# Attention: turning the probabilities in two 64-row halves of the array instead of whole 128-row blocks

## The diff under test

Each 128x128 block of probabilities is turned as two 64x128 pieces: rows 0 to 63 through the upper row half of the array into the first bank of `pair`, rows 64 to 127 through the lower half into the second, 64 columns each. A step has sixteen transposes for eight. A bank then holds all eight blocks for 64 of the rows, so TensorE waits once for both copies of the step before, both banks are finished at the end of the sixteen, and the two copies wait for all of them. `half_of(pair, t)` is bank t, `tile_of(t)` the rows of half t (F is 64, P is 128, NC is 8).

```diff
-    turned_columns = lambda c: slice((c % 2) * 2 * P + (c // 2 % 2) * P, (c % 2) * 2 * P + (c // 2 % 2) * P + P)
+    turned_columns = lambda c, t: slice((c % 2) * 2 * P + (c // 2 % 2) * P + t * F, (c % 2) * 2 * P + (c // 2 % 2) * P + (t + 1) * F)
...
-                for h in range(2):
-                    if q >= 1:
-                        pe.wait_ge(turned_read, 2 * (q - 1) + h + 1)
-                    for mc in range(h * G, (h + 1) * G):
-                        last = nc.tensor.transpose(k.pair[:, mc * P:(mc + 1) * P], a.probs[q % 3][:, mc * P:(mc + 1) * P], k.ident[:, :])
-                    last.then_inc(turned, 1)
+                if q >= 1:
+                    pe.wait_ge(turned_read, 2 * q)
+                for mc in range(NC):
+                    for t in range(2):
+                        last = nc.tensor.transpose(half_of(k.pair, t)[:, mc * F:(mc + 1) * F], a.probs[q % 3][tile_of(t), mc * P:(mc + 1) * P], k.ident[tile_of(t), tile_of(t)])
+                        if mc == NC - 1:
+                            last.then_inc(turned, 1)
...
-                turned_block = k.pair[:, :].rearrange("p (m n) -> p m n", n=P)
-                for h in range(2):
-                    act.wait_ge(turned, 2 * q + h + 1)
-                    nc.scalar.activation(a.probs_t[n % 2][:, h * G:(h + 1) * G, turned_columns(c)], turned_block[:, h * G:(h + 1) * G, :], ACT.Copy).then_inc(turned_read, 1)
+                act.wait_ge(turned, 2 * q + 2)
+                for t in range(2):
+                    nc.scalar.activation(a.probs_t[n % 2][:, :, turned_columns(c, t)], half_of(k.pair, t).rearrange("p (m n) -> p m n", n=F), ACT.Copy).then_inc(turned_read, 1)
```

## The computation

```python
def gat_layer(x, graph, W, b):
    h = x @ W
    s = jnp.einsum('bnd,bmd->bnm', h, h) * graph
    s = jnp.where(s == 0.0, NEG_INF, s)
    a = jax.nn.softmax(s, axis=2)
    return jnp.einsum('bnm,bmd->bnd', a, h) + b
heads = jax.vmap(lambda W, b: gat_layer(flow_x, graph, W, b))(Wh, bh)
x = jax.nn.leaky_relu(cat(heads), negative_slope=0.01)
out = gat_layer(x, graph, W_out, b_out)
return jax.nn.leaky_relu(out, negative_slope=0.01)
```

## Where the time went without the edit

| what | before |
|---|---|
| time, median of 3 runs (lowest to highest) | 500.92 us (499.17 to 518.12) |
| time of the profiled execution | 499.18 us |
| its span on the slowest core | 497.2 us |
| TensorE (PE) busy | 432.4 us, 87% |
| VectorE (DVE) busy | 376.3 us, 76% |
| ScalarE (ACT) busy | 282.2 us, 57% |
| transposes of the probabilities, PE L484, x576 | 78.0 us busy |
| copies of the turned blocks, ACT L658, x144 | 77.9 us busy, 593 ns each |
| exponentials, ACT L647, x72 | 82.9 us busy, 1151 ns each |

### One profiled run, no edit

How to read it: one execution, slowest core, us unless ns; L and a number is a source line. 1 busy time by engine, 2 the same in 40 slices (tenths; PEclk the granted TensorE clock), 3 DMA queues, 4 the chain that set the end, 5 groups by cost and what they waited for, 6 DMA issues and landing times. The chain is left out here.

```text
span 497.2 us, 6867 instructions; the slowest of 8 cores (490.9 to 497.2 us)
## 1 busy us (share of the span) xinstructions
PE 432.4 (87%) x2614; PEld 220.5 (44%) x2614; DVE 376.3 (76%) x513; ACT 282.2 (57%) x433; POOL 89.8 (18%) x55
## 2 busy tenths in 40 slices
PE   3999899869999999999999999996778869887761
PEld 1444655335545455555555555653563332223211
DVE  0009876699988889899888989239664769999974
ACT  1000112378776777776767767625833587799932
POOL 1000000100000010100101010100003277899940
PEclk9899999999999999999999999999997879999995
DMA  7979400600000000000000000000006000000000
GB/s 206 279 134 266 144 6 1 170 0 1 1 1 2 0 1 0 2 2 1 0 1 0 1 3 0 1 1 0 1 1 170 1 0 0 2 0 1 0 1 21
DMA packets 13616, 17.72 MB, mean 36 GB/s; under 512 B 8960, under 2 KB 10240, under 8 KB 13456
## 3 DMA queue, kind: packets, MB, share of 16 engines
q1 hardware_dynamic: 13584, 17.28, 13.0%
HBM read 17.02 MB, written 0.26 MB: 35 GB/s over the span
## 5 line engine op out<-in xcount | busy, mean ns | idle before, releaser
L647 ACT ACTIVATE l_probs<-l_probs,l_neg_max 128x1024 f32<-128x1024 f32 x72 | 82.9, 1151 | 33.4 <-DVE l_neg_max L735 33.4
L723 DVE TENSOR_TENSOR l_scaled_scores<-wide,adj_rows 128x1024 f32<-128x1024 f32 x72 | 88.0, 1222 | 10.8 <-PE wide L472 10.1
L658 ACT ACTIVATE l_probs_t<-pair 128x512 f32<-128x512 f32 x144 | 77.9, 593 | 25.9 <-PE pair L484 25.7
L484 PE MATMUL pair<-ident,l_probs 128*128 128x128 f32 x576 | 78.0, 278 | 13.1 <-ACT l_probs_t L658 8.7
L735 DVE CUSTOM_DVE_ANT_0 l_probs<-l_scaled_scores,l_probs 128x1024 f32<-128x1024 f32 x72 | 87.7, 1218 | 0.1
L484 PEld LDWEIGHTS pair<-ident,l_probs 128*128 128x128 f32 x576 | 61.6, 140 | 53.3 <-ACT l_probs L647 35.1
L472 PE MATMUL wide<-l_keys,l_xt 64*128 64x512 f32 x256 | 72.0, 640 | 0.2 <-DVE l_scaled_scores L723 0.2
L497 PE MATMUL spare<-l_probs_t,xn 128*64 128x256 f32 x480 | 65.0, 392 | 0.0
L730 DVE TENSOR_SCALAR l_probs<-l_scaled_scores 128x1024 f32<-128x1024 f32 x72 | 53.2, 739 | 8.0 <-PE pair L484 7.6
L497 PEld LDWEIGHTS spare<-l_probs_t,xn 128*64 128x64 f32 x480 | 29.1, 136 | 44.1 <-issue 30.1
L1204 DVE SCALAR_TENSOR_TENSOR adj_rows<-wide,l_agg_f,l_beta 128x1024 f32<-128x1024 f32 x32 | 41.0, 1282 | 5.5 <-PE wide L990 5.3
(11 more groups left out here) (281 smaller groups left out, 544.2 us busy)
## 6 DMA issues: line engine op xcount, KB each, us to landing
adjT<-in_adjT SPq DMA_DIRECT2D x8, 512.0 KB, 9.9
adj_rows<-in_adj SPq DMA_DIRECT2D x8, 512.0 KB, 9.5
adjT_early<-in_adjT SPq DMA_DIRECT2D x1, 2048.0 KB, 10.2
l_adjT_late<-in_adjT SPq DMA_DIRECT2D x1, 2048.0 KB, 10.8
l_w_raw<-in_weight SPq DMA_DIRECT2D x2, 768.0 KB, 18.7
l_whT<-in_WhT SPq DMA_DIRECT2D x2, 256.0 KB, 20.6
l_wh<-in_Wh SPq DMA_DIRECT2D x2, 256.0 KB, 4.6
l_maskT<-in_HT SPq DMA_DIRECT2D x2, 256.0 KB, 3.8
```

What stands on the lines that cost most here:

```text
L484: last = nc.tensor.transpose(k.pair[:, mc * P:(mc + 1) * P], a.probs[q % 3][:, mc * P:(mc + 1) * P], k.ident[:, :])
L647: nc.scalar.activation(a.probs[q % 3][:, :], a.probs[q % 3][:, :], ACT.Exp, bias=a.neg_max[:, col:col + 1], scale=-1.0, accum_out=a.sums[: ...
L658: nc.scalar.activation(a.probs_t[n % 2][:, h * G:(h + 1) * G, turned_columns(c)], turned_block[:, h * G:(h + 1) * G, :], ACT.Copy).then_in ...
L723: nc.vector.tensor_tensor(by_parity(a.scaled_scores[q % 2][:, :]), by_parity(k.wide[q % 2][:, :]), adj_by_parity(q % NC), ALU.mult).then_i ...
```

## Expected

The prediction took TensorE to bound the attention and summed 500.9 + 1.4 (transposes) - 7 (borders) + 2.5 (waits) to about 498 us. It said 497, as a border can save somewhat more, between 488 and 506.

## Timing with the edit

The edit saved 3.5% of the run time.

The change makes the kernel faster: 0.9652 of the time before, 95% interval 0.9623 to 0.9682.

The account below looks back on a forecast made before the run.

Parts of the forecast that it names:

- TensorE bounds the attention: Attention, 130 to 350 us: TensorE busy 211.31 of 220 us, so what shortens its queue by a step counts up to 72 times.
- sixteen half transposes take as long as eight whole ones: Turning of the probabilities: sixteen take 1.11 us as in an earlier layer, eight 1.09; +0.02 us a step, about +1.4 in all.
- a border between groups of one array shape saves 0.10 us: Between turning and scores, now of one shape: about one such border a step saves 0.10 us, 72 x 0.10 = 7 us.
- the coarser waits cost 2 to 3 us: Copies start after all the turning; TensorE waits about 0.2 us at seven projections, about 0.5 us at two pass ends.
- The strongest way to the other side: Row halves don't load weights side by side: turning nearly 1.9 us, kernel about 555 us; chance of over 2% slower 0.12.

## Looking back

### Why the prediction was wrong

It said 497 us, between 488 and 506, most likely within 2%. The kernel came to 483.71 us, 3.5% faster.

- **That TensorE bounds the attention: right for the eight heads, not for the output pass.** Before the change it was busy 50.00 of 50 us in the middle of the heads. With most of the mask instruction taken from VectorE, the kernel before gained only 0.35% (497.47 us), a head, from one projection to the next, took 28.4 us as with the full mask, and the gain lay in the first steps and the output pass (27.5 to 25.8 us).
- **That sixteen half transposes take as long as eight whole ones: wrong, and this is the step that failed.** The prediction forecast 1.11 us for 1.09, +1.4 us in all, from an earlier layer that sends 64x128 against 64 columns in two halves and takes 1.11 us for sixteen. Measured is 0.71 us, and TensorE's busy time at the transposes fell by 26.4 us (78.0 to 51.6). The row that it took the price from had the right shape and the wrong operation: that layer multiplies, and its sixteen records are eight products of two passes each. With the transposes sent as plain products the kernel took 560.28 us, and a pass 56 ns on average, as in that layer; a transposing pass of the same shape and banks takes 32 ns. Why a pass of a plain product is slower stays open.
- **Main cause of the measured outcome: transposes in the two row halves run at the same time, and each has half the columns.** A whole 128x128 transpose started 109 ns after the one before it. A 64x128 one starts 62 ns after the one before it in the same half, and with the halves taking turns two start 4 ns apart: a block every 62 ns in place of 109. With the eight of one half sent before the eight of the other, where only three pairs overlapped, a turning took 1.02 us and the kernel 492.31 us, so more than half of the gain (0.9853 of the time before, against 0.9652) is the overlap of the halves. The rest of it, 1.5%, comes from the overlap that was left there and the saved borders together; how it divides between them was not tried. Half the columns alone save nothing: at 62 ns each and without overlap sixteen would take some 1.2 us (an estimate). The Trainium skill, in "TensorEngine Tiling (Array Packing)", section Key Properties, says that different tiles can load weights and multiply in parallel; the starts 4 ns apart agree.
- **That a border between groups of one array shape saves 0.10 us: right in size.** Scores begin 0.16 us before the turning ends, values, in the other shape, 0.07 us. The same section of the Trainium skill says that changing the tiling mode drains TensorE; the smaller overlap at the change agrees, though with modelled ends it can't show a full drain. But the border was the prediction's only gain, and it is the small one: 0.09 us a step beside 0.38 us from the turning itself (1.09 to 0.71).
- **That the coarser waits cost 2 to 3 us: right within the interval.** Put alone into the kernel before, they cost 0.65% (0.44 to 0.85), about 3.2 us, 0.4 us of it a head.
- **The strongest way to the other side, row halves that don't work side by side and a turning near 1.9 us: it did not happen.** Even with one half after the other a turning took 1.02 us.
- **What the sum lacked: a ceiling.** Had the turning been sized rightly, 72 times 0.38 + 0.09 us would have given 34 us, twice the gain; so the time missed by less than the step did. VectorE was busy 44.13 of 50 us in the heads before, which is 25.0 us of work a head, and a head now takes 25.8 us, with VectorE busy 48.62 of 50 us. With its mask instruction cut to an eighth of the columns the changed kernel fell by about another 2%, to 472.73 us, and the change was worth 24.7 us in place of 17.5. A head then took 24.9 us, 3.5 us less than before the change, which is about what the sum gives: eight steps of 0.47 us, less 0.4 us for the coarser waits, is 3.4 us (an estimate). Nor do all 72 steps count: the output pass, eight of them, took 27.5 us before and 27.6 us after.

### What to carry to other kernels

A price taken from another row must match in operation as well as in shape: look at how many passes a source line makes (16 records for 8 products) before its pace is used, for a transposing pass took 32 ns here and a pass of a plain fp32 product 56 ns. When data is turned through TensorE and TensorE is the limit, splitting a transpose into two row halves, with the work of both halves close together in the queue and a bank for each, is worth trying: here it took a turning from 1.09 to 0.71 us. And bound a gain by the next engine before adding it up, in the stretch where the change acts: VectorE's 25.0 us of work a head, beside TensorE's 28.4 us, held back 7 of some 25 us.

### What the runs showed of the hardware

- Transposes in the two row halves start 4 ns apart and keep each the pace of their half, 62 ns.
- Two transposes in a row in the same half cost nothing, as long as the other half follows: with pairs of two the turning took 0.71 us and the kernel 481.61 us, with eight and eight, where only three pairs overlapped, 1.02 us and 492.31 us. The Trainium skill, in "TensorE: Matmul & The Clock Gate", section Part 3, says that weight loads overlap multiplications in flight only where the row group differs; the loss with eight and eight agrees with that, and by pairs of two the overlap reaches further than the next neighbour.
- TensorE's records did not start in program order across the halves. With eight and eight, the first pass of the following scores, in the upper half, began at 209.66 us and the last three transposes, ahead of it in the program and in the lower half, from 209.71 us on; other steps and cores show the same. The same section of the Trainium skill says that multiplications start and end strictly in order; this trace differs in the starts, and its ends are modelled, so they tell nothing of it.
